# Grouped queries: the low part of the squares of the later eight batches made by VectorE

### What does this kernel compute?

```python
def _rmsnorm(x, w, eps=EPS):
    xf = x.astype(jnp.float32)
    var = jnp.mean(xf * xf, axis=-1, keepdims=True)
    return (xf * jax.lax.rsqrt(var + eps)).astype(x.dtype) * w
...
# per head of the queries: q = rmsnorm(x @ Wq + bq, qn_w)
```

### What does the change do?

GpSimd makes the low part of the squares of the first half only (line 1789 before); VectorE makes that of the second half, in its order of instructions directly ahead of the same head's variance. TensorE's sums of squares wait for both, on two semaphores.

```diff
--- before.py
+++ after.py
@@ -1751,7 +1751,7 @@
         qn = env.sb(ctx, "gq_qn", [P, 4, N], F32)
         sem = lambda n: env.sem(f"gq_{n}")
         v_own, split_ready, one_ready = sem("v_own"), sem("split_ready"), sem("one_ready")
-        q_ps, q_copied, sq_low = sem("q_ps"), sem("q_copied"), sem("sq_low")
+        q_ps, q_copied, sq_low, sq_low_own = sem("q_ps"), sem("q_copied"), sem("sq_low"), sem("sq_low_own")
         ss_ps, var_ready, rs_ready = sem("ss_ps"), sem("var_ready"), sem("rs_ready")
         rb_ps, qn_ready, hi_done, q_done = sem("rb_ps"), sem("qn_ready"), sem("hi_done"), sem("q_done")
         block = ctx.enter_context(nc.Block())
@@ -1770,6 +1770,12 @@
 
         def source(i):
             return qn[:, i % 4, :].rearrange("p (b s) -> p b s", s=S)
+
+        def square_low(eng, i, done):
+            eng.wait_ge(q_copied, i + 1)
+            if i >= 4:
+                eng.wait_ge(ss_ps, i // 2 - 1)
+            eng.tensor_tensor(sql[:, i % 4, :], sq[:, i % 4, :], upper(sq[:, i % 4, :]), ALU.subtract).then_inc(done, 1)
 
         @block.sync
         def _(sp):
@@ -1782,12 +1788,7 @@
             pool.memset(one16[:, :], 1.0).then_inc(one_ready, 1)
             for h in range(GH + 1):
                 if h < GH:
-                    for i in (2 * h, 2 * h + 1):
-                        pool.wait_ge(q_copied, i + 1)
-                        if i >= 4:
-                            pool.wait_ge(ss_ps, i // 2 - 1)
-                        pool.tensor_tensor(sql[:, i % 4, :], sq[:, i % 4, :], upper(sq[:, i % 4, :]),
-                                           ALU.subtract).then_inc(sq_low, 1)
+                    square_low(pool, 2 * h, sq_low)
                 if h:
                     pool.wait_ge(var_ready, h)
                     if h >= 3:
@@ -1808,7 +1809,8 @@
             def squares(h):
                 if h:
                     pe.wait_ge(var_ready, h)
-                pe.wait_ge(sq_low, 2 * h + 2)
+                pe.wait_ge(sq_low, h + 1)
+                pe.wait_ge(sq_low_own, h + 1)
                 for f in range(2):
                     i = 2 * h + f
                     for t in range(4):
@@ -1898,6 +1900,7 @@
                                 sh.kv[:, n, :, :].bitcast(BF16).rearrange("p k (e w) -> p k e w", w=2)[:, :, :, 1], ALU.subtract)
             for h in range(GH + 3):
                 if 1 <= h <= GH:
+                    square_low(v, 2 * h - 1, sq_low_own)
                     variance(h - 1)
                 if 2 <= h < GH + 2:
                     scaled(2 * h - 4)
```

### Where does the old version spend its time?

The page is one execution under the profiler, slowest core; times in us unless marked ns, Lnnn a source line. Parts: engine busy times, 40 slices in busy tenths (PEclk is TensorE's granted clock), DMA queues, the critical chain, the costliest instruction groups (busy, mean ns, idle before and its releaser), DMA issues. The chain is left out here.

```text
span 2317.8 us, 58001 instructions
## 1 busy us (share of the span) xinstructions
PE 2111.6 (91%) x24253; PEld 1662.6 (72%) x24318; DVE 1572.7 (68%) x3093; ACT 1184.7 (51%) x2119; POOL 1562.6 (67%) x1366
## 2 busy tenths in 40 slices
PE   5888888999869668899999999999999999987997
PEld 3666667777745356688888888888888888854454
DVE  4799988777745695566666666667666676654334
ACT  4767776767611326555555555555555555521111
POOL 5334334332226346799999999999999999972664
PEclk9999999999979688899999999999999999998999
DMA  6454554545332100000000000000000000001531
GB/s 176 123 165 121 169 169 123 156 126 144 98 119 76 55 1 28 34 29 29 28 2 28 28 29 28 28 24 6 29 29 28 28 28 2 29 10 61 152 117 37
DMA packets 91466, 156.15 MB, mean 67 GB/s; under 512 B 14673, under 2 KB 70702, under 8 KB 91206
## 3 DMA queue, kind: packets, MB, share of 16 engines
q1 hardware_dynamic: 85062, 140.14, 19.7%
q0 software_dynamic: 6144, 12.30, 2.1%
HBM read 89.94 MB, written 25.58 MB: 50 GB/s over the span
## 5 line engine op out<-in xcount | busy, mean ns | idle before, releaser
L2295 DVE SCALAR_TENSOR_TENSOR gc_s<-ps,gc_rk,gc_mask 128x224 f32<-128x224 f32 x768 | 304.8, 446 | 227.7 <-PE ps L2117 224.0
L412 POOL TENSOR_TENSOR ll_cl<-ll_c,ll_ch 128x1000 bf16<-128x1000 f32 x48 | 107.8, 2247 | 351.8 <-ACT ll_ch L664 351.8
L2038 POOL TENSOR_TENSOR gc_pl<-gc_s 128x896 bf16<-128x896 f32 x192 | 321.8, 1690 | 7.6 <-ACT gc_s L2241 7.5
L2230 ACT ACTIVATE x_chan<-ps,cols 128x512 f32<-128x512 f32 (+1 forms) x192 | 130.0, 677 | 346.1 <-PE ps L2083 345.8
L2134 PE MATMUL ps<-gc_vf,gc_s 128*112 128x129 bf16 x1536 | 285.2, 224 | 0.5 <-POOL gc_pl L2038 0.5
L2095 PE MATMUL ps<-shared_w,shared_raw 128*128 128x128 bf16 x4608 | 283.5, 218 | 0.0
L2134 PE MATMUL ps<-gc_vf,gc_pl 128*112 128x129 bf16 x1536 | 282.8, 221 | 0.0
L2134 PE MATMUL ps<-gc_vl,gc_s 128*112 128x128 bf16 x1536 | 282.3, 219 | 0.0
L2095 PEld LDWEIGHTS ps<-shared_w,shared_raw 128*128 128x128 bf16 x4608 | 270.6, 96 | 13.4 <-ACT gc_kf L2231 0.4
L2083 PE MATMUL ps<-shared_raw,shared_w 128*128 128x512 bf16 (+1 forms) x1088 | 262.6, 377 | 8.8 <-POOL gc_vf L2022 5.5
L2241 ACT ACTIVATE gc_s<-gc_s 128x896 f32<-128x896 f32 x192 | 182.9, 953 | 146.2 <-DVE gc_s L2329 143.2
(11 more groups left out here) (271 smaller groups left out, 5487.3 us busy)
## 6 DMA issues: line engine op xcount, KB each, us to landing
ll_c<-in_ctx_t SPq DMA_DIRECT2D x48, 500.0 KB, 6.3
ll_kk<-ll_kh SPq DMA_DIRECT2D x384, 62.5 KB, 2.3
shared_raw<-ctx_split SPq DMA_DIRECT2D x32, 750.0 KB, 5.2
ll_kk<-ll_kl POOLq DMA_DIRECT2D x192, 62.5 KB, 2.3
ctx_split<-ll_ch SPq DMA_DIRECT2D x48, 250.0 KB, 5.0
ctx_split<-ll_cl SPq DMA_DIRECT2D x48, 250.0 KB, 5.6
e_wtb<-e_rows SPq DMA_DIRECT2D x16, 448.0 KB, 5.4
e_w<-in_w1b SPq DMA_DIRECT2D x8, 736.0 KB, 4.9
```

The costliest lines, as they stand in the source:

```text
L2038: pool.tensor_tensor(pl[:, h, lo:hi, :], s[:, h, lo:hi, :], high_of(h, lo, hi, 0, QN), ALU.subtract).then_inc(p_ready, 1)
L2295: m = v.scalar_tensor_tensor(s[:, k % 2, t, :].rearrange("p (a q) -> p a q", q=S), ps[:, SC_BANK[j % 2], o:o + QN].rearrange("p (a q) -> p ...
```

### What were the times without the change?

| | |
|---|---|
| time, median of 3 runs | 2322.01 us (2321.57 to 2323.15) |
| profiled execution, its time and its span | 2319.6 us, 2317.8 us |
| squares of the stage, first and last | 885.9 us, 943.6 us |
| busy from 915 to 930 us, of 15.00 us | PE 15.00, ACT 12.79, POOL 13.08, DVE 9.28 |
| granted TensorE clock from 915 to 930 us | 1.00 of full speed |

### What happened to the run time?

Run time stayed within half a per cent, up by 0.27%.

With the change the kernel takes 2329.38 us (median of 10 runs), against 2322.94 us for the kernel before beside it (10 runs): a ratio of 1.0027 with a 95% interval of 1.0017 to 1.0037. By the medians it is slower by 6.4 us.

A forecast was written before the change was run, and what follows sets the result against it. TensorE set the pace at 3.94 us a head; the change makes a loop of about 4.45. Twelve heads at 0.50 (6.0 us) plus 1.8 less 0.2 for the last gave 2322.0 + 7.6 = 2329.6 us, range 2327.0 to 2332.0.

The forecast's parts named there:

- The idle time that was no room: VectorE before each variance: its 1.16 us wait is for the same head's squares, which need the added instruction, so not room.
- The size of the loop: VectorE to TensorE, twelve heads: squares start 0.50 us late each head, a loop of about 4.45 us, 6.0 us in all.
- The last head: Last head, without a projection: its squares follow the previous ones by 4.45 us instead of 2.62, 1.8 us more.
- GpSimd's earlier powers: Last head: powers made earlier by GpSimd give back perhaps 0.2 us of the 1.8 us.
- The relief of GpSimd: Middle of the stage: GpSimd's low parts are ready before TensorE needs them, so relieving it saves nothing.
- The rival that the prediction called strongest: Subtraction fits VectorE's 1.16 us idle, TensorE's pace stays, last head's 0.85 us wait disappears: 2321.2 us; within 0.2% given 0.10.

### Why was the prediction right?

**The main cause.** The forecast was 7.6 us slower, 2329.6 us, and 2329.38 us was measured, 6.4 us slower by the medians and 7.9 us by the two traces of the stage. That the whole time was met within 0.2 us is in part luck: the forecast started from 2322.0 us, the kernel before measured 2322.94 us beside the changed one, and single runs of the changed kernel spread from 2325.12 to 2330.95 us. The direction is shown; that it is more than 0.2% slower, as forecast with a chance of 0.88, is likely and not certain (ratio 1.0027, interval 1.0017 to 1.0037). The cause is that TensorE's sums of squares came to wait for an instruction that stands in VectorE's order behind the whole previous turn of scalings and low parts. With that, VectorE and TensorE wait for each other in one loop of 4.47 us a head, where TensorE alone had set 3.94. Shown twice over: moved ahead of the two low parts, the same instruction on the same engine left a head at 3.94 us and the kernel at 2323.03 us beside 2321.06 us for the kernel before (ratio 1.0002, 0.9993 to 1.0011); and a subtraction of the same size, added to the kernel before in the bad place but with nobody waiting for it, left a head at 3.94 us and the kernel at 2322.90 us (ratio 1.0004, 0.9995 to 1.0012).

**The idle time that was no room.** The prediction said that VectorE's wait of 1.16 us before each variance looks like room and isn't, since the variance waits for squares that need the added instruction. That held: after the change the wait was still 1.15 us. When the instruction was moved, or when nobody waited for it, the wait shrank to 0.62 us, by the 0.54 us that the added instruction takes beside its neighbours.

**The size of the loop.** Forecast were 0.50 us for each of twelve heads, from one subtraction (0.62 us, less an overlap of 0.09) ending 0.14 us ahead of the squares. Measured were 0.53 us, 6.4 us for twelve heads instead of 6.0: the overlap was 0.08 us instead of 0.09, and the next scalings came 1.45 us behind the squares instead of 1.43. Nearly the whole of the instruction was paid because VectorE's turn had hardly any slack. In the kernel before, its low parts ended at 916.42 us and the next squares started at 916.59, 0.17 us later. Had they waited for VectorE, 0.14 of it would have gone from its end to their start; so by these rows only about 0.03 us was to spare in a head. A second subtraction in the same place found no slack at all: it added another 0.54 us a head and took the kernel to 2336.61 us.

**The last head.** Forecast were 1.8 us more for the last head, with 0.2 us given back by GpSimd's earlier powers. Measured were 2.05 us from variance to variance, and 0.6 us given back: 0.3 by the end of the stage, and 0.3 by its start, which the forecast had not counted and which cannot be put down to the change, as it took 17.2 to 18.0 us in the six traces. The last squares came 4.47 us behind the ones ahead of them, as the loop asks, but their variance followed them by 1.29 us instead of 1.01. TensorE stood for 2.68 us ahead of these squares, having no projection left; then its granted clock fell from 1.00 to 0.50 in the midst of them, and their later matmuls were 0.09 us apart where they had been 0.05. In the kernel before they all ran at 1.00. This term the forecast did not have; it is about 0.3 us. That the parts add up to 7.9 us, near the 7.6, is thus the work of small errors of either sign.

**The relief of GpSimd.** The prediction gave it no worth in the middle of the stage, and that held: with GpSimd relieved and VectorE's instruction left out, a head stayed at 3.94 us, the stage at 75.3 us (75.2 before), and the kernel took 2318.72 us beside 2321.06 us (ratio 0.9992, 0.9983 to 1.0001). The rival that the prediction called strongest counted the last head's wait of 0.85 us for GpSimd as a gain if the loop did not close. That step was wrong: the wait vanished, yet the last variance came 2.70 us after the one ahead of it, as in the kernel before, because it stood behind two low parts in VectorE's order. Behind that variance the stage was 0.44 us shorter, and ahead of the third one 0.59 us longer, at a lower granted clock. So relieving GpSimd won nothing that the times can tell from zero; whether the 0.44 us at the end is its worth, this one trace does not show.

**What one pair of traces hides.** The two profiled spans differ by 10.9 us; 4.6 of them lie ahead of the stage, in instructions that the change does not touch, and -1.6 behind it. The interval of the ratio, 3.9 to 8.6 us, holds the 7.9 us by which the stage grew.

### What carries over to other kernels?

Before idle time of an engine is filled, ask what the wait at its end is for: when that in turn needs the new instruction, the time is no room. Then add up the loop from one turn to the next; whatever the instruction adds beyond the slack that is left in it (here 0.03 us) is paid at each turn. Moved work should stand in its new engine's order soon after its input is there, ahead of work that the loop does not wait for; here that was worth 0.53 us a head, nearly the whole loss. And an engine that is busy for 13 of 15 us need not be the bottleneck while another shows no gap. Before it is relieved, see whether anything waits for it, and whether an earlier result would let the next step start any earlier.

### What did the runs show of the hardware?

In the kernel with two VectorE subtractions in a row ahead of the squares, GpSimd's own subtraction of 128 x 448 elements fell beside the second of them and took 1.19 us (median of 16) instead of 0.93. Timeline of that kernel:

```profile
906.59 0.62 DVE L1780 TENSOR_TENSOR gq_sql<-gq_sq 128x448 bf16<-128x448 f32 x1
906.80 1.20 POOL L1780 TENSOR_TENSOR gq_sql<-gq_sq 128x448 bf16<-128x448 f32 x1 [1.57 <-ACT gq_sq L1859]
```

VectorE started first and kept its 0.62 us; GpSimd, 0.21 us behind, took about 0.26 us longer by the profile's record, and so in every head in which the two fell together. In the changed kernel GpSimd's subtraction starts after VectorE's has ended (915.16 against 915.03) and takes 0.93 us. The Trainium skill, in "SBUF — State Buffer", section "SBUF: two separate sides", says that a VectorE instruction with two inputs in SBUF and a GpSimd instruction reading SBUF exclude each other from a shared pair of ports: whichever starts first holds it for its whole length. The trace agrees that the later one is held up, though by 0.26 us and not by the 0.41 us for which both were running. That the ports are the cause, no run here shows. The squares waited for VectorE's low part and not for GpSimd's, so the heads were not lengthened by it.
